# A decoder layer on one core: the second batch's scan work re-ordered among the first batch's chain

## The edit

- On VectorE the second batch's `scan` (product, recurrence and wait) is split into `products` and `recurrences` over three buffers, and most of them stand later, up to `weigh(0)`. The second batch's elimination begins behind `weigh(0)`. `key_vectors` is split, and `gated(0)` stands ahead of its second half.
- ScalarE copies the reps 4 to 12 of the second batch from PSUM to SBUF (`rep_copies`), and their products read the copy. The first five copies lie in `M`, so the states are copied later.
- The reps of the second batch lie among the first batch's score maxima on TensorE, the transposes of its key states behind `head_rows(0)`.
- The first batch's scores go round three banks (`score_bank`), the second batch's two. Its first four up chunks have four banks.
- `keep_warm` products, whose output is not read, are added.
- In the loop of 64 steps the `TAIL` of the second batch stands later and closer together, and the 16 score maxima take six steps instead of eight.

```diff
@@
                   ("tr", 2), ("tr", 3), ("rep", 10), ("tr", 4), ("rep", 11), ("rep", 12)],
-                 ["k", "q", "ksum", "zb", "zf", "qT", "gh", "qss", "g2"] + [("rep", n) for n in range(7)]
-                 + [("tr", d) for d in range(NK)] + [("rep", n) for n in range(7, NR)])
+                 ["k", "q", "ksum", "zb", "zf", "qT", "gh", "qss", "g2"] + [("rep", n) for n in range(NR)]
+                 + [("tr", d) for d in range(NK)])
+        KEPT = 4
...
         def front_bank(b, item):
-            if b:
-                return FRONT[1].index(item) % 4
             if isinstance(item, tuple):
                 kind, n = item
+                if b:
+                    return 1 + n % 3 if kind == "rep" else (2, 3, 1, 2, 3)[n]
                 return (n + 3) % 4 if kind == "rep" else (7, 4)[n % 2]
-            return FIRST_BANKS[item]
+            return FRONT[1].index(item) % 4 if b else FIRST_BANKS[item]
...
+        def rep_copy(n):
...
+            if n < KEPT + 5:
+                return M[:].rearrange("p i j g -> p (i j g)")[:, (n - KEPT) * S:(n - KEPT + 1) * S]
+            return (sq, qsq, beta, kinv)[n - KEPT - 5]
...
+        def score_bank(b, i):
+            return (6, 7, 0)[i % 3] if b == 0 else 6 + i % 2
@@
                 kind, n = item
+                if kind == "rep" and b and n >= KEPT:
+                    return "rep_sb", n - KEPT + 1
                 return ("rep_used", NR * b + n + 1) if kind == "rep" else ("m_ready", state_read(b, n))
...
         def h_bank(b, n):
-            return n % 2 if b == 0 else (0, 1, 6, 7)[n % 4]
+            if b == 0:
+                return (0, 1, 5, 6)[n] if n < FC else n % 2
+            return (0, 1, 6, 7)[n % 4]
...
-        TAIL = dict(solutions=21, head_outputs=22, head_squares=25, attn_projection=27, x1_rows=29,
-                    x1_transposes=31, cross_queries=32, score_maxima=33, maxima=41, scores=44, head_rows=47,
-                    norm_transposes=48, cross_projection=49, x2_rows=51, x2_transposes=53, logits=54,
-                    weigh=55, gate_transposes=58, bias_rows=59)
+        TAIL = dict(solutions=30, head_outputs=31, head_squares=34, attn_projection=35, x1_rows=37,
+                    x1_transposes=38, cross_queries=39, score_maxima=40, maxima=46, scores=48, head_rows=51,
+                    norm_transposes=52, cross_projection=53, x2_rows=55, x2_transposes=57, logits=58,
+                    weigh=59, gate_transposes=62, bias_rows=63)
...
+        def maxima_tiles(q):
...
+            k = q - TAIL["score_maxima"]
+            if k in range(6):
+                n = (0, 3, 6, 9, 12, 14)[k]
+                return range(n, n + 1), range(n + 1, (3, 6, 9, 12, 14, 16)[k])
+            return (), ()
@@
-            sp.wait_ge(s["rep_used"], NR + NK)
+            sp.wait_ge(s["rep_sb"], NK - KEPT)
             for k in range(2):
...
                 first_weights(k, 2 + k, 1 + k)
-            sp.wait_ge(s["rep_used"], 2 * NR)
+            sp.wait_ge(s["rep_sb"], NR - KEPT)
             for k in range(2):
@@
                 qd, st = divmod(i, 5)
-                if i < 2:
+                ahead = 3 - b
+                if i < ahead:
                     pe.wait_ge(s["qm_ready"], b + 1)
                 else:
-                    pe.wait_ge(s["p_ready"], 20 * b + i - 1)
+                    pe.wait_ge(s["p_ready"], 20 * b + i - ahead + 1)
                 keys = Kr[:, b, qd, :, :].rearrange("p a n -> p (a n)") if st == 0 else KS[:, b, qd, st - 1, 0:P]
-                inc(mm(PS[:, 6 + i % 2, :], keys, QS[:, qd, :], start=True, stop=True), "sc_ready")
+                inc(mm(PS[:, score_bank(b, i), :], keys, QS[:, qd, :], start=True, stop=True), "sc_ready")
@@
                 qd, st = divmod(i, 5)
-                if i < 18:
-                    scores(b, i + 2)
+                if i < 17 + b:
+                    scores(b, i + 3 - b)
                 if st == 0:
@@
                 pe.wait_ge(s["gT_sb"], b + 1)
+                if b == 0:
+                    pe.wait_ge(s["gelu_ready"], 3)
                 for t in range(TB):
@@
                     pe.wait_ge(s["ws_ready"], r + (E * b + u + 1))
-                if b == 0 and n >= 2 or b == 1 and n < 2:
-                    pe.wait_ge(s["gelu_ready"], FC * E * b + n - 1)
+                if b == 0 and n >= FC or b == 1 and n < 2:
+                    pe.wait_ge(s["gelu_ready"], n - FC + 1 if b == 0 and n < FC + 2 else FC * E * b + n - 1)
                 elif b == 1 and n >= 4:
@@
                 front(1, ("rep", n))
+            keep_warm(5, 3)
             solutions(0)
             head_outputs(0, range(DH))
+            head_squares(0)
             front(1, ("rep", 3))
-            head_squares(0)
+            attn_projection(0)
             front(1, ("rep", 4))
             front(1, ("rep", 5))
-            attn_projection(0)
-            front(1, ("rep", 6))
+            keep_warm(5, 2)
             x1_transposes(0)
             cross_queries(0)
-            for d in range(NK):
-                front(1, ("tr", d))
             pe.wait_ge(s["ks_ready"], 1)
-            early = {1: ("rep", 7), 5: ("rep", 8)}
+            early = {1: ("rep", 6), 3: ("rep", 7), 5: ("rep", 8), 7: ("rep", 9), 9: ("rep", 10), 11: ("rep", 11),
+                     13: ("rep", 12)}
             for n in range(NQ * TB):
...
             maxima_transposes(0)
-            front(1, ("rep", 9))
             keep_warm(5, 2)
             pe.wait_ge(s["v_ready"], 1)
-            early = {1: ("rep", 10), 4: ("rep", 11), 9: ("rep", 12)}
-            scores(0, 0)
-            scores(0, 1)
+            pe.wait_ge(s["gate_ready"], 2)
+            for i in range(3):
+                scores(0, i)
             for i in range(20):
                 cross_step(0, i)
-                if i in early:
-                    front(1, early[i])
             head_rows(0)
+            front(1, ("tr", 0))
+            front(1, ("tr", 1))
             norm_transposes(0)
+            front(1, ("tr", 2))
             cross_projection(0)
+            front(1, ("tr", 3))
+            front(1, ("tr", 4))
+            keep_warm(0, 2)
             x2_transposes(0)
+            keep_warm(0, 1)
             logits(0)
@@
                     up_chunk(*divmod(u, E), c)
+                score_maxima(1, maxima_tiles(q)[0])
                 if q == TAIL["scores"]:
...
                     part(1)
-                if 0 <= q - TAIL["score_maxima"] < 8:
-                    score_maxima(1, range(2 * (q - TAIL["score_maxima"]), 2 * (q - TAIL["score_maxima"]) + 2))
+                score_maxima(1, maxima_tiles(q)[1])
             with pe.Fori(0, E - 2, 2) as r:
@@
                 else:
-                    act.wait_ge(s["solved"], b)
+                    act.wait_ge(s["rep_used"], NR + KEPT + 5)
                     copy(dst, qtok.rearrange("p (g i) -> p i g", i=DH), "act_chain")
@@
                     act.wait_ge(s["pv_done"], 20 * b + i - 7)
-                step(A(prob[i % 8], PS[:, 6 + i % 2, :], ACT.Exp, scale=SM_SCALE), "p_ready")
+                step(A(prob[i % 8], PS[:, score_bank(b, i), :], ACT.Exp, scale=SM_SCALE), "p_ready")
@@
+            def rep_copies(b):
...
+                act.wait_ge(s["solved"], b)
+                for n in range(KEPT, NR):
+                    if n == KEPT + 5:
+                        act.wait_ge(s["kvec_ready"], b + 1)
+                    act.wait_ge(s["rep_ready"], NR * b + n + 1)
+                    copy(rep_copy(n), PS[:, front_bank(b, ("rep", n)), :], "rep_sb")
@@
             cross_queries(0)
-            right_sides(1)
             regularised(1)
-            states(1)
+            rep_copies(1)
             maxima(0)
...
                 exps(0, i)
+            right_sides(1)
+            states(1, range(3))
             norm_columns(0)
+            states(1, range(3, NM))
             layer_rstd(2)
@@
-            def key_vectors(b):
+            def unit_keys(b):
@@
+            def key_vectors(b):
@@
-                dve.wait_ge(s["rep_ready"], NR * b + n + 1)
-                emit(V.tensor_tensor(dst, (kc if n < NK else kbeta)[:], PS[:, front_bank(b, ("rep", n)), :], ALU.mult),
-                     "rep_used")
+                if b and n >= KEPT:
+                    dve.wait_ge(s["rep_sb"], n - KEPT + 1)
+                    replicated = rep_copy(n)
+                else:
+                    dve.wait_ge(s["rep_ready"], NR * b + n + 1)
+                    replicated = PS[:, front_bank(b, ("rep", n)), :]
+                emit(V.tensor_tensor(dst, (kc if n < NK else kbeta)[:], replicated, ALU.mult), "rep_used")
@@
-            def scan(b, n):
-                product(b, n, prod)
-                recurrence(b, n, prod)
+            places = (prod, flat(x2[:, 0]), flat(x2[:, 1]))
...
+            def wait_scan(b, n):
                 name, value = scanned(b, n)
...
+            def products(*ns):
...
+                for n in ns:
+                    if n >= 3:
```

(73 more changed lines are left out.)

## What the kernel has to compute

```
def step(carry, inp):                      # recurrent attention, one token
    h_kk, h_kv = carry
    fexp = jnp.exp(ft)[..., None, None]
    bkt = bt[..., None] * kt
    h_kk = fexp * h_kk + jnp.einsum('bhi,bhj->bhij', bkt, kt)
    h_kv = fexp * h_kv + jnp.einsum('bhi,bhj->bhij', bkt, vt)
    qs = cg_solve(h_kk + diag_lamb, qt, CG_ITERS)
    ot = jnp.einsum('bhi,bhij->bhj', qs, h_kv)
...
og = o * gate
og = og * jax.lax.rsqrt(jnp.mean(og * og, axis=-1, keepdims=True) + NORM_EPS)
x = _layernorm(x + (og.reshape(b, n, d) * norm_weight) @ Wo)
...
scores = jnp.einsum('bhqd,bhkd->bhqk', q, k) * scale     # cross attention
O = jnp.einsum('bhqk,bhkd->bhqd', jax.nn.softmax(scores, axis=-1), v)
x = _layernorm(x + O @ Wo + bo)
...
logits = -dist2 + jnp.einsum('bld,ed->ble', x, rw) + rb  # experts
w = jax.nn.softmax(top_k(logits, 4))
hidden = gelu(x @ w1[e] + b1[e]);  exp_out = hidden @ w2[e] + b2[e]
x = _layernorm(x + sum of w * exp_out over the chosen 4)
```

## The kernel as it stood

| what | before |
|---|---|
| median of 3 runs | 432.82 us (432.71 to 435.09) |
| profiled execution | 433.16 us, span 431.2 us |
| busy: TensorE, VectorE, ScalarE, GpSimd | 355.0, 269.5, 193.7, 117.0 us |
| chain that ended last | TensorE 61%, VectorE 27%, ScalarE 7% |
| first batch's solutions on TensorE | 78.36 us |
| first score maximum on VectorE | 112.24 us |
| first up chunk of the experts on TensorE | 167.41 us |
| first up chunks' wait for a free bank (ScalarE's gelu) | 1.24 us |
| granted TensorE clock, 84.4 to 112.0, 125.0 to 150.4, 150.4 to 167.4, 212 to 320 us | 0.88, 0.93, 0.66, 0.98 |
| busy TensorE and VectorE, 125.0 to 150.4 us | 21.82 and 20.17 of 25.4 us |
| busy TensorE and VectorE, 212 to 320 us | 98.64 and 59.52 of 108 us |

### Its profile

One profiled execution on the slowest core, in us unless ns is written; L12 is line 12 of the kernel. 1 busy time (PEld: TensorE's weight loads), 2 busy tenths in 40 slices (PEclk: granted clock), 3 DMA queues, 4 the chain that ended last, 5 costly groups with the idle time before them and its releaser, 6 DMA issues.

```text
span 431.2 us, 5963 instructions
## 1 busy us (share of the span) xinstructions
PE 355.0 (82%) x1976; PEld 266.0 (62%) x1976; DVE 269.5 (63%) x521; ACT 193.7 (45%) x327; POOL 117.0 (27%) x111
## 2 busy tenths in 40 slices
PE   8996304665788746999689999899999999999994
PEld 4352101221543235899658689549888999999994
DVE  3899999898796856899983777114544122122124
ACT  3663770013406514444318723764856444444442
POOL 5829400003200000445222222202324244344310
PEclk9998855688969975899989999999999999999998
DMA  6000000001100100032202111101131232232220
GB/s 194 8 2 2 0 0 0 0 0 49 51 0 0 49 2 0 1 99 79 70 20 79 49 50 49 51 0 51 56 92 58 91 98 63 83 98 81 66 73 24
DMA packets 17108, 19.80 MB, mean 46 GB/s; under 512 B 6440, under 2 KB 8384, under 8 KB 17088
## 3 DMA queue, kind: packets, MB, share of 16 engines
q1 hardware_dynamic: 17088, 19.55, 14.9%
HBM read 19.01 MB, written 0.52 MB: 45 GB/s over the span
## 4 chain that ended last, share of the span: by engine, by line
PE 61%; DVE 27%; ACT 7%; issue 3%; ACTq 0%; DVEq 0%
PE PS L589 21%; PE PS L577 6%; PE PS L579 6%; PE PS L578 6%; DVE tmp L1042 5%; DVE M L1042 4%; DVE Akk L1042 3%; PE PS L387 3%; DVE nmx L1178 3%; PE PS L466 2%; PE PS L436 2%; PE PS L479 2%; DVE rpiv L1119 2%; PE PS L472 2%; ACT Pt L824 1%
## 5 line engine op out<-in xcount | busy, mean ns | idle before, releaser
L589 PEld LDWEIGHTS PS<-wrep,hid 128*128 128x128 f32 x1024 | 134.2, 192 | 11.7 <-issue 1.1
L855 ACT ACTIVATE hid<-PS,b_sb 128x512 f32<-128x512 f32 x128 | 87.0, 687 | 110.1 <-PE PS L579 109.9
L589 PE MATMUL PS<-wrep,hid 128*128 128x128 f32 x1024 | 135.2, 276 | 0.0
L1012 POOL TENSOR_TENSOR w1H<-wrep,onesq 128x512 fp32r<-128x512 f32 x32 | 42.3, 1321 | 274.5 <-PE PS L579 218.7
L577 PE MATMUL PS<-x2H,w1H 128*128 128x512 f32 x128 | 62.9, 491 | 1.6 <-ACT hid L855 1.5
L1244 DVE SCALAR_TENSOR_TENSOR x<-PS,gslot,x 128x128 f32<-128x128 f32 x56 | 15.8, 344 | 59.7 <-PE PS L589 59.7
L579 PE MATMUL PS<-x2H,w1L 128*128 128x512 f32 x128 | 51.7, 404 | 0.0
L578 PE MATMUL PS<-x2L,w1H 128*128 128x512 f32 x128 | 51.6, 403 | 0.0
L387 PE MATMUL PS<-xT_sb,wrep 128*128 128x512 f32 x52 | 30.1, 691 | 22.4 <-issue 22.4
L1014 POOL TENSOR_TENSOR w1L<-wrep,w1H 128x512 fp32r<-128x512 f32 x32 | 43.4, 1355 | 2.5
L1244 DVE SCALAR_TENSOR_TENSOR x<-PS,gates,x 128x128 f32<-128x128 f32 x68 | 19.1, 345 | 19.8 <-PE PS L589 19.6
(11 more groups left out here) (218 smaller groups left out, 474.4 us busy)
## 6 DMA issues: line engine op xcount, KB each, us to landing
wrep<-in_w1T SPq DMA_DIRECT2D x32, 256.0 KB, 2.8
wrep<-in_w2T SPq DMA_DIRECT2D x32, 256.0 KB, 2.6
xT_sb<-in_xT SPq DMA_DIRECT2D x2, 256.0 KB, 2.7
x_sb<-in_xTok SPq DMA_DIRECT2D x1, 512.0 KB
b_sb<-in_b1T SPq DMA_DIRECT2D x32, 2.0 KB, 2.4
out<-x_sb SPq DMA_DIRECT2D x2, 256.0 KB, 2.7
xw_sb<-in_xw SPq DMA_DIRECT2D x1, 256.0 KB, 4.1
wqkv_sb<-in_wqkv SPq DMA_DIRECT2D x1, 192.0 KB, 2.5
```

The lines of the kernel that those rows point to most:

```text
L589: last = mm(PS[:, y_bank(u) if bank is None else bank, t * P:(t + 1) * P], hid[:, u % 2, c, t * P:(t + 1) * P], w2_sb[:, u % 2, c, :], sta ...
L855: A(hid[:, u % 2, c, :], PS[:, h_bank(b, n), :], ACT.Gelu, bias=b1_sb[:, u % 2, c:c + 1]).then_inc(s["gelu_ready"], 1)
L1012: Gp.tensor_tensor(chunks(w1H), chunks(w1_sb), bc(onesq[:], 1, FC), ALU.mult).then_inc(wh_ready[k], 1)
```

## Forecast, written ahead of the run

Bound by the first batch's attention chain until 167.4 us, then by TensorE unless the second batch's chain makes it wait; -4 - 3 + 1 - 4.5 + 0.5 - 2 - 5.7 + 5 = -12.7 us from 432.8, so 420 us, 413 to 427.

## On the chip

Run time went down by 3.1%.

| what | before | after |
|---|---|---|
| median | 432.99 us (432.71 to 435.09, 4 runs) | 420.15 us (419.58 to 420.35, 4 runs) |
| ratio after to before | | 0.9691, 95% interval 0.9659 to 0.9723 |
| span of the profiled execution | 431.2 us | 418.3 us |
| first score maximum on VectorE | 112.24 us | 104.20 us |
| first score product on TensorE | 129.37 us | 120.88 us |

Timeline of VectorE, after, 84 to 105 us (start, length, line, operation, tiles, and in brackets the idle time before it with what ended it); these lines answer.

What follows compares the result with a forecast made beforehand.

Steps and rivals of the forecast that it cites:

- Gate product, head norm and residual: First batch's chain on VectorE: gate product and residual no longer wait behind second-batch recurrences, about 4.0 us less.
- Transposes and scans leave the way to the maxima: Ahead of the first batch's score maxima: five groups of transposes and three scans leave, 3 us less.
- Seven replication products among the maxima: First batch's score maxima: seven replication products stand among them instead of two, 1 us more.
- Score steps: First batch's scores: without three replication products and with a third bank, 16.4 us instead of 20.9, 4.5 less.
- ScalarE's state copies: On ScalarE, state copies ahead of the column copy, a cost of 0.5 us.
- the free banks with a busier TensorE: At the first expert chunks: four free banks (a wait of 1.2 us) and TensorE kept busier, 2.0 us less.
- The wait of 5.7 us for the solutions goes: Expert loop: TensorE's wait for the second batch's solutions disappears, moved from step 21 to 30, 5.7 us less.
- The closer spacing costs 5 us: Expert loop behind the solutions: x1 rows wait a 1.6 us step longer, projection and maxima stand closer; 5 us charged.

## Review

### Why the prediction was right

The time forecast was 420 us (from 432.8) and 420.15 us was measured. The range and the direction hold. In the profiled execution three terms of the sum are right to half a microsecond; the others are off by 1.4 to 2.9 us each, and these misses cancel, so that the closeness of the time is luck.

**The main cause.** Until VectorE has solved the second batch, TensorE cannot get on with it, and VectorE is the engine without slack. The change fills time in which VectorE waited for the first batch's chain (its idle time between 84.4 us and the solutions falls from 22.7 to 14.2 us), so that the first up chunk comes at 151.2 instead of 167.4 us and the second batch's solutions at 212.4 instead of 217.7 us; and it puts the solutions nine expert steps further on, so that from there to the end 205.9 us are left instead of 213.5. 5.3 + 7.6 = 12.9 us is the whole difference of the spans. Both halves are needed for all of it. With the early chain kept but the solutions at their old step the kernel took 425.05 us, 8.0 us less than the kernel before and 4.9 us more than the changed one. With the solutions four steps later in the kernel before, and nothing else changed, it took 433.73 us against 433.09, no gain at all.

**Gate product, head norm and residual, 4.0 us forecast: right.** From the first batch's solutions to the x1 rows (the normalised rows behind the first attention) it took 20.4 us before (78.36 to 98.72) and 16.5 us after (79.15 to 95.63), 3.9 us less. It came from the gate product and the head norm alone: from the head norm to the residual it took 2.8 us both times, as the recurrence there was replaced by a wait of 1.35 us for TensorE. With the first four products and recurrences put back to their old places the time rose by 2.9 us, and these rows came after 20.2 us again.

**Transposes and scans leave the way to the maxima, 3 us forecast: somewhat too small.** From the x1 rows to the first maximum it took 13.5 us before and 8.6 after, 5.0 us less.

**Seven replication products among the maxima, 1 us of loss forecast: right.** The sixteen maxima took 12.4 us before and 12.9 after, 0.5 us more.

**Score steps, 4.5 us forecast: right.** 20.9 us became 16.05. With two banks instead of three they took 18.4 us, so the bank gives 2.3 us of the 4.8.

**From the last maximum to the first score product, nothing forecast:** 4.7 us before, 3.8 after. The first batch's solutions came 0.8 us later in the profiled execution after, with no cause in the change that the trace shows; in two kernels with the same program up to the first up chunk they came at 78.22 and 77.95 us, so this is scatter. In these two the first up chunk came at 149.48 and 149.15 us instead of 151.20. The figures for the part ahead of it are good to about 2 us in all.

**ScalarE's state copies, a loss of 0.5 us, and the free banks with a busier TensorE, 2.0 us of gain: the place was wrong.** From the last value product to the first up chunk it took 17.2 us before and 14.3 us after, 2.9 us less where the two terms together gave 1.5, while the granted clock went from 0.66 to 1.00. The wait at the first chunks stayed (1.24 us before, 1.14 us after): it only moved from the third chunk to the fifth. And the unread products, which should keep the clock up, are worth nothing that shows in the end: without them the clock was 0.87 in that stage, which took 15.5 us, and the kernel took 420.48 us against 420.15. TensorE still waited 2.8 us for the second batch's solutions, as with the products, for VectorE sets when they come.

**The wait of 5.7 us for the solutions goes: this step failed.** 2.8 us of it stayed. The prediction took the solutions as ready early because the first up chunk is early, and saw TensorE as the bound from that chunk on. But VectorE is busy without a pause from 166.5 us to the solutions. It begins the elimination at 157.2 us, now with the first row too (7.7 us of work that stood ahead of the first up chunk before), and does two more accumulations in between (2.3 us). So the first up chunk gains 16.2 us and the solutions only 5.3. TensorE reached them 2.8 us too early. Part of that wait comes from the further steps themselves: with the solutions at step 25 instead of 30 no split of weights on GpSimd fell beside VectorE's substitution, and it was done 1.9 us sooner.

**The closer spacing costs 5 us: right in kind, mis-sized.** From the solutions to the second batch's scores the loop does 18 steps instead of 23, five steps of 1.585 us (one up chunk and one down block by the timeline), that is 7.9 us of work less, and yet it takes 52.2 us both before and after. The charge is nearly 7.9 us: TensorE is idle for 6.9 instead of 1.2 us in that stretch, and the granted clock is 0.94 instead of 0.97. It is not a loss against the old spacing: with that spacing and the solutions at step 25 the kernel took 420.08 us, as the saved small waits were paid with a wait of 8.8 us for the solutions. Here it made no difference whether steps stood ahead of the solutions or behind them, as TensorE waited at one of the two places anyway.

The steps up to the first up chunk brought 16.2 us where 12.0 were forecast, and the part behind it lost 3.3 us where a gain of 0.7 was forecast: two misses of about 4 us that cancel. (The wait and the spacing alone would make a loss of 5.0 us; 0.5 us came back ahead of the solutions and 1.2 behind the scores.) Either miss alone would have given about 416 or 424 us, still inside 413 to 427, so the range did not need this luck, but the hit to 0.15 us did. The wrong sentence was that TensorE is the bound behind the first up chunk, as long as the second batch's chain does not make it wait: it does make it wait, and until the second batch is solved VectorE is the bound.

### What to carry to other kernels

When a stage comes earlier, look for the next point where two engines meet and ask which of them is late there: what counts is the idle time taken from the engine that is late at that point, here VectorE, not the microseconds by which another engine's first instruction moves. Moving a wait to a later step helps only if the engine that is waited for gets ahead by it; an in-order queue brings the same wait back at the next buffer it has to free. With the solutions four steps later in the kernel before, a wait of 5.7 us for them became one of 5.1 us for an accumulation. And before adding work that keeps a clock up, check that the engine's speed there reaches the end: take it out once and time it.

### What the runs showed of the hardware

VectorE's work on the elimination is lengthened by GpSimd's splitting of the expert weights, which runs beside it. Timeline of VectorE and then of GpSimd in the changed kernel, 171 to 183 us and, further down, around 205 us:

```profile
171.91 0.96 DVE L1084 TENSOR_TENSOR tmp<-M,Akk 128x768 f32<-128x768 f32 x1
172.91 1.93 DVE L1084 TENSOR_TENSOR M<-M,tmp 128x768 f32<-128x768 f32 x1
...
178.79 1.93 DVE L1084 TENSOR_TENSOR M<-M,tmp 128x768 f32<-128x768 f32 x1
180.76 1.92 DVE L1084 TENSOR_TENSOR tmp<-M,Akk 128x768 f32<-128x768 f32 x1
182.71 0.96 DVE L1084 TENSOR_TENSOR M<-M,tmp 128x768 f32<-128x768 f32 x1
...
204.25 1.53 DVE L1084 TENSOR_TENSOR tmp<-Akk 128x384 f32<-128x384 f32 x1
205.82 1.52 DVE L1084 TENSOR_TENSOR Akk<-Akk,tmp 128x384 f32<-128x384 f32 x1
```

```profile
172.10 1.92 POOL L1054 TENSOR_TENSOR w1H<-wrep,onesq 128x512 fp32r<-128x512 f32 x1 [3.92 <-PE PS L606]
174.10 1.88 POOL L1056 TENSOR_TENSOR w1L<-wrep,w1H 128x512 fp32r<-128x512 f32 x1
178.28 1.63 POOL L1054 TENSOR_TENSOR w1H<-wrep,onesq 128x512 fp32r<-128x512 f32 x1 [2.31 <-PE PS L606]
179.99 1.87 POOL L1056 TENSOR_TENSOR w1L<-wrep,w1H 128x512 fp32r<-128x512 f32 x1
...
204.09 1.28 POOL L1054 TENSOR_TENSOR w1H<-wrep,onesq 128x512 fp32r<-128x512 f32 x1 [3.87 <-PE PS L606]
```

The same shape takes 0.96 us alone and 1.93 us beside a GpSimd operation; GpSimd's own operations are lengthened too, from 1.28 us elsewhere to between 1.6 and 1.9. The nine VectorE operations that are so lengthened between 166 and 212 us add up to about 8 us, on the engine that sets when the solutions come. In the kernel before it is about 7.4 us in nine operations, so it is hardly a part of the difference. No run took all of it away. But in the kernel with the solutions at step 25 GpSimd had no split to do during the substitution, and there the same two operations were short:

```profile
202.56 0.56 DVE L1083 TENSOR_TENSOR tmp<-Akk 128x384 f32<-128x384 f32 x1
203.15 0.56 DVE L1083 TENSOR_TENSOR Akk<-Akk,tmp 128x384 f32<-128x384 f32 x1
```

From the first operation of the substitution to the end of its last it took 7.5 us there and 9.5 us in the changed kernel.

The Trainium skill, "SBUF — State Buffer", section "Who interferes with whom", states that a VectorE instruction with two SBUF inputs contends with a GpSimd instruction that reads SBUF, and that one of the two is held until the other has finished. The trace agrees in kind: only operations with both inputs in SBUF are lengthened, and the accumulations, which read one of their two tiles from PSUM, stay at 340 to 352 ns each over all 27 recorded ones from 166.4 to 212.9 us, some of which overlap a GpSimd operation (the four at 197.74 us stand beside one from 197.58 to 198.87). The three lengthened operations of 1.92 and 1.93 us above each end 0.8 us behind the end of the GpSimd operation that was under way when they began.

The other unexpected thing is how little the clock was worth. Without the unread products TensorE ran at the lower level around the first up chunks (granted clock 0.50), 0.63 us for a product of 512 columns against 0.39, and the time did not change by more than the runs resolve: 420.48 against 420.15 us.
